# An FFN fused behind attention: first FFN block in two halves from slot 4, a new order within a slot, and the last four tiles' FFN activations kept in SBUF

**Profile.** How to read it: one execution, slowest core, us unless ns; L and a number is a source line. 1 busy time by engine, 2 the same in 40 slices (tenths; PEclk the granted TensorE clock), 3 DMA queues, 4 the chain that set the end, 5 groups by cost and what they waited for, 6 DMA issues and landing times.

```text
span 1656.6 us, 23040 instructions; the slowest of 8 cores (1650.1 to 1656.6 us)
## 1 busy us (share of the span) xinstructions
PE 1500.2 (91%) x7328; PEld 642.8 (39%) x7328; DVE 814.2 (49%) x1522; ACT 683.2 (41%) x1145; POOL 128.7 (8%) x132
## 2 busy tenths in 40 slices
PE   2567789999999988999999999997999999999998
PEld 0222234444444433344444444333444444444443
DVE  2566666556666655556665566531023333333333
ACT  1334556666666644566666666652300000000000
POOL 2011101010110101110010101100000000000000
PEclk8678889999999999999999999999999999999999
DMA  9942112214343352212122121247165245424421
GB/s 186 173 101 77 39 51 90 90 64 111 106 127 103 93 125 76 103 65 77 64 88 91 64 77 64 82 160 267 64 223 177 98 156 179 177 97 158 176 78 47
DMA packets 36788, 184.06 MB, mean 111 GB/s; under 512 B 4112, under 2 KB 4128, under 8 KB 33216
## 3 DMA queue, kind: packets, MB, share of 16 engines
q1 hardware_dynamic: 32400, 117.98, 19.9%
q0 software_dynamic: 4272, 64.60, 15.6%
HBM read 138.00 MB, written 75.50 MB: 129 GB/s over the span
## 4 chain that ended last, share of the span: by engine, by line
PE 82%; ACT 5%; DVE 4%; issue 3%; DMA 3%; ACTq 2%; DVEq 1%; POOL 1%; POOLq 0%; SPq 0%
PE FB L454 24%; PE YS L511 13%; PE SS L511 13%; PE DQ L373 7%; PE YS L417 5%; PE DK L363 4%; PE DK L431 4%; PE SS L396 4%; PE DQ L431 3%; ACT sb_hst L563 3%; PE DQ L454 2%; ACT sb_E L546 2%; DMA sb_wq<-wq 2%; ACTq L521 1%; PE FB L440 1%
## 5 line engine op out<-in xcount | busy, mean ns | idle before, releaser
L454 PE MATMUL FB<-sb_ln3T,sb_w 128*128 128x512 bf16 x1856 | 441.6, 381 | 19.6 <-ACT sb_hst L563 17.1
L546 ACT ACTIVATE sb_E<-SS 128x1024 bf16<-128x1024 f32 x280 | 286.2, 1022 | 112.0 <-PE SS L396 102.0
L454 PEld LDWEIGHTS FB<-sb_ln3T,sb_w 128*128 128x128 bf16 x1856 | 175.6, 98 | 237.5 <-issue 39.8
L563 ACT ACTIVATE sb_hst<-FB,sb_b1f 128x512 bf16<-128x512 f32 x232 | 159.4, 687 | 258.7 <-PE FB L454 248.6
L520 ACT ACTIVATE sb_st<-sb_st,sb_epsc 128x1 f32<-128x1 f32 x128 | 37.0, 289 | 444.3 <-DVE sb_st L790 425.6
L417 PE MATMUL YS<-sb_E,sb_VR 128*128 128x512 bf16 x560 | 159.2, 385 | 5.3 <-DVE sb_yT L695 5.1
L373 PE MATMUL DQ<-sb_wq,sb_lnT 128*128 128x512 bf16 x512 | 124.9, 388 | 8.2 <-DMA sb_wq<-wq 8.2
L396 PE MATMUL SS<-sb_qT,sb_KT 64*128 64x512 bf16 x560 | 112.6, 398 | 19.0 <-ACT sb_E L546 19.0
L785 DVE TENSOR_TENSOR sb_w<-SS,sb_w 128x512 f32<-128x512 f32 x32 | 22.1, 691 | 203.2 <-PE SS L511 114.4
L643 DVE TENSOR_REDUCE sb_st<-sb_sq 128x8 f32<-128x512 bf16 (+1 forms) x96 | 57.0, 593 | 114.0 <-ACT sb_sq L533 114.0
L511 PE MATMUL SS<-sb_w,sb_hb 128*128 128x512 bf16 x512 | 111.8, 379 | 0.0
(11 more groups left out here) (78 smaller groups left out, 1465.4 us busy)
## 6 DMA issues: line engine op xcount, KB each, us to landing
hs<-sb_hst SPq DMA_DIRECT2D x64, 512.0 KB, 3.0
sb_xa<-x SPq DMA_DIRECT2D x32, 512.0 KB, 4.7
sb_xr<-x SPq DMA_DIRECT2D x32, 512.0 KB, 5.4
x1s<-sb_xr SPq DMA_DIRECT2D x32, 512.0 KB, 3.7
sb_hb<-hs POOLq DMA_DIRECT2D x4, 4096.0 KB, 17.4
sb_w<-hs POOLq DMA_DIRECT2D x4, 4096.0 KB, 17.0
sb_w<-x1s SPq DMA_DIRECT2D x32, 512.0 KB, 4.1
y<-sb_w SPq DMA_DIRECT2D x32, 512.0 KB, 2.9
```

The lines of the kernel that those rows point to most:

```text
L454: ins = e.matmul(f_bank(f)[:, :], w1[:, off:off + 128], ln3T[sup % 2][:, c * 512:(c + 1) * 512], start=(c == 0), stop=(c == 7))
L546: e.activation(E[n % 4][:, :], SS[:, :], AF.Exp, scale=0.125).then_inc(S["a_exp"], 1)
L563: e.activation(hst[b % 2][:, (f % 4) * 512:(f % 4) * 512 + 512], f_bank(f)[:, :], AF.Relu, bias=b1f[:, m:m + 1]).then_inc(S["a_f"], 1)
```

**Starting point.**

| what | value |
|---|---|
| time, median of 3 runs | 1660.67 us |
| time of the profiled execution | 1658.14 us |
| span of its slowest core | 1656.6 us (cores from 1650.1) |
| TensorE (PE) busy | 1500.2 us, 91% |
| VectorE (DVE) busy | 814.2 us, 49% |
| ScalarE (ACT) busy | 683.2 us, 41% |
| GpSimd (POOL) busy | 128.7 us, 8% |
| first FFN matmul into FB (L454) | 1856 matmuls, 441.6 us |
| PE share of the chain that ended last | 82% |

**Task.**

```python
def attn(x, Wq, Wkv, Wproj):
    q = (x @ Wq.T).reshape(B, T, H, d).transpose(0, 2, 1, 3)
    k, v = jnp.split(x @ Wkv.T, 2, axis=2)      # each to (B, KV, T, d)
    q = q / (jnp.linalg.norm(q, axis=-1, keepdims=True) + EPS)
    k = k / (jnp.linalg.norm(k, axis=-1, keepdims=True) + EPS)
    q = q * cos + rotate_half(q) * sin
    k = k * cos + rotate_half(k) * sin
    k, v = jnp.repeat(k, 4, axis=1), jnp.repeat(v, 4, axis=1)
    mask = (cols <= rows) & (cols > rows - 512)
    scores = jnp.where(mask, jnp.einsum('bhqd,bhkd->bhqk', q, k) / 8, -jnp.inf)
    y = jnp.einsum('bhqk,bhkd->bhqd', jax.nn.softmax(scores, axis=-1), v)
    return y.transpose(0, 2, 1, 3).reshape(B, T, C) @ Wproj.T

def ffn(x, w1, b1, w2, b2):
    h = jax.nn.relu(jnp.einsum('bsd,dw->bsw', x, w1) + b1)
    return jnp.einsum('bsw,wd->bsd', h, w2) + b2

x = x + layernorm(attn(layernorm(x), Wq, Wkv, Wproj))
x = x + layernorm(ffn(layernorm(x), w1, b1, w2, b2))
```

**Patch.** F_POS gives the positions of a slot that hold an FFN group. The first block (32 groups' worth) is now computed for two tiles at a time, with two sets of FFN columns per group (16 matmuls of 256 columns in place of 8 of 512), in slots 4 to 9 with 5, 5, 5, 5, 6 and 6 groups; from slot 10 on, the groups lie eight to a slot as before, at other positions. The transposes of ln3 move to position 6 and from FB to DQ1 (for the last two tiles, to SS). On ScalarE, recips stands before exps at its position, and rstd_of(3) moves to the next slot; on VectorE, y_out stands ahead of the other work of its position, and ln3_stats moves to position 9. The last 32 groups are written by the Relu straight into hb0; the second stage starts with their four tiles and reads seven blocks back.

```diff
@@
 POSITIONS = 10
-F_POS = (1, 2, 3, 4, 5, 6, 8, 9)
+F_POS = (0, 1, 3, 4, 5, 7, 8, 9)
 F_LAG = 6
+F_EARLY = {4: (0, 4, 7, 8, 9), 5: (0, 4, 7, 8, 9), 6: (0, 4, 7, 8, 9), 7: (0, 4, 7, 8, 9),
+           8: (0, 2, 4, 7, 8, 9), 9: (0, 2, 4, 7, 8, 9)}
+F_EARLY_AT = [(i, p) for i in sorted(F_EARLY) for p in F_EARLY[i]]
 W2_SLOT = 10
 NF = NTILES * 8
+F_KEPT = NF - 32
+ORDER = list(range(NTILES - 4, NTILES)) + list(range(NTILES - 4))
 def chunks_of(i):
@@
         DQ1 = ps("DQ1", [128, 512])
         FB = ps("FB", [128, 512])
         t12 = DQ1[:, :].bitcast(BF16)
-        t3 = FB[:, :].bitcast(BF16)
+        t3_ss = SS[:, 0:512].bitcast(BF16)
+        def t3_bank(j):
+            return t12 if j + 2 < NTILES else t3_ss
         S = {s: ctx.enter_context(nc.semaphore(s)) for s in SEMS}
@@
         def f_of(i, p):
-            if i < F_LAG or p not in F_POS:
+            if (i, p) in F_EARLY_AT:
+                return F_EARLY_AT.index((i, p))
+            if i < F_LAG + 4 or p not in F_POS:
                 return None
             return 8 * (i - F_LAG) + F_POS.index(p)
-        def groups_until(i, p):
-            return 8 * (i - F_LAG) + sum(q < p for q in F_POS) if i >= F_LAG else 0
         F_TWO = 8 * (NTILES - F_LAG)
@@
             def spill_h(b):
                 e.wait_ge(S["a_f"], 4 * b + 4)
                 sup, part = b // 8, b % 8
-                e.dma_start(out=h_d[sup, :, part * 2048:(part + 1) * 2048],
-                            in_=hst[b % 2][:]).then_inc(S[f"d_h{b % 2}"], 16)
+                if sup == 0:
+                    half, part = b // 4, b % 4
+                    dst = h_d[0].rearrange("p (m t) -> p m t", m=MFF)
+                    e.dma_start(out=dst[:, part * 8:part * 8 + 8, half * 256:half * 256 + 256],
+                                in_=hst[b % 2][:].rearrange("p (m t) -> p m t", m=8)).then_inc(S[f"d_h{b % 2}"], 16)
+                else:
+                    e.dma_start(out=h_d[sup, :, part * 2048:(part + 1) * 2048],
+                                in_=hst[b % 2][:]).then_inc(S[f"d_h{b % 2}"], 16)
             load_xa(0)
             load_xa(1)
@@
                     load_xa(i + 2)
                 if i < NTILES:
                     load_xr(i)
-                if i >= F_LAG:
+                if F_LAG + 4 <= i < F_LAG + NTILES - 4:
                     spill_h(2 * (i - F_LAG))
+                elif i < F_LAG + 4:
+                    for f in range(sum(at < (i, 0) for at in F_EARLY_AT), sum(at < (i + 1, 0) for at in F_EARLY_AT)):
+                        if f % 4 == 3:
+                            spill_h(f // 4)
                 if 1 <= i <= NTILES:
                     store_x1(i - 1)
-                if i >= F_LAG:
+                if F_LAG + 4 <= i < F_LAG + NTILES - 4:
                     spill_h(2 * (i - F_LAG) + 1)
             def load_x1(j):
                 if j >= 3:
                     e.wait_ge(S["v_out"], j - 2)
-                e.dma_start(out=x1r[j % 3], in_=x1_d[j]).then_inc(S[f"d_x1{j % 3}"], 16)
+                e.dma_start(out=x1r[j % 3], in_=x1_d[ORDER[j]]).then_inc(S[f"d_x1{j % 3}"], 16)
             for p in range(3):
                 e.wait_ge(S[f"d_x1w{p}"], 16 * ((NTILES + 2 - p) // 3))
...
@@
                     w2_part(2)
                     w2_part(3)
-            def load_h(b):
-                sup_done = 16 * (4 * (b + 1))
+            def load_h(q):
+                sup = q - 1
+                sup_done = 16 * (4 * (sup + 1))
                 e.wait_ge(S["d_h0"], sup_done)
                 e.wait_ge(S["d_h1"], sup_done)
-                if b == 1:
+                if q == 1:
                     e.wait_ge(S["p_f"], NF)
-                if b >= 2:
-                    e.wait_ge(S["p_ff"], 8 * (b - 1))
-                e.dma_start(out=hb[b % 2], in_=h_d[b]).then_inc(S[f"d_hb{b % 2}"], 16)
-            for b in range(NSUPER):
-                load_h(b)
+                else:
+                    e.wait_ge(S["p_ff"], 8 * (q - 1))
+                e.dma_start(out=hb[q % 2], in_=h_d[sup]).then_inc(S[f"d_hb{q % 2}"], 16)
+            for q in range(1, NSUPER):
+                load_h(q)
             e.wait_ge(S["d_hb1"], 16 * (NSUPER // 2))
@@
             def t2(j, part):
                 if part == 0:
                     e.wait_ge(S["v_rope"], j + 1)
+                    if j >= 3:
+                        e.wait_ge(S["v_t3"], j - 2)
                     cols = (0, 1, 2, 3, 8, 9)
                 else:
                     e.wait_ge(S["v_t2"], 2 * j + 1)
@@
                                    start=(c == 0), stop=(c == 7))
                 ins.then_inc(S["p_pj"], 1)
-            def t3_out(j, groups):
+            def t3_out(j):
                 e.wait_ge(S["g_ln3"], j + 1)
-                if groups > 0:
-                    e.wait_ge(S["a_f"], groups)
+                if j + 2 < NTILES:
+                    e.wait_ge(S["v_qkn"], 3 * min(j + 4, NTILES))
+                    e.wait_ge(S["v_t2"], 2 * min(j + 3, NTILES))
+                else:
+                    e.wait_ge(S["a_exp"], STEP0[NTILES])
+                    e.wait_ge(S["v_t3"], j)
+                t3 = t3_bank(j)
                 for c in range(8):
                     ins = e.transpose(t3[:, c * 128:(c + 1) * 128], ln3[:, c * 128:(c + 1) * 128], ident[:])
                 ins.then_inc(S["p_t3"], 1)
-            def ffn1(f, turned):
+            def ffn1(f):
                 sup, m = f // 32, f % 32
                 if f == 0:
                     e.wait_ge(S["d_w1"], 64)
-                e.wait_ge(S["v_t3"], turned)
+                e.wait_ge(S["v_t3"], 4 * (sup + 1) if f >= 32 else 2 * (f // 16 + 1))
                 if f == F_TWO + 1:
                     e.wait_ge(S["v_t2"], 2 * NTILES)
                 if f > 0:
                     e.wait_ge(S["a_f"], f if f <= F_TWO else f - 1)
-                for c in range(8):
-                    off = (c * 8 + m // 4) * 512 + (m % 4) * 128
-                    ins = e.matmul(f_bank(f)[:, :], w1[:, off:off + 128], ln3T[sup % 2][:, c * 512:(c + 1) * 512],
-                                   start=(c == 0), stop=(c == 7))
+                if f < 32:
+                    for u in range(2):
+                        m = 2 * (f % 16) + u
+                        for c in range(8):
+                            off = (c * 8 + m // 4) * 512 + (m % 4) * 128
+                            o = c * 512 + f // 16 * 256
+                            ins = e.matmul(FB[:, u * 256:u * 256 + 256], w1[:, off:off + 128],
+                                           ln3T[0][:, o:o + 256], start=(c == 0), stop=(c == 7))
+                else:
+                    for c in range(8):
+                        off = (c * 8 + m // 4) * 512 + (m % 4) * 128
+                        ins = e.matmul(f_bank(f)[:, :], w1[:, off:off + 128], ln3T[sup % 2][:, c * 512:(c + 1) * 512],
+                                       start=(c == 0), stop=(c == 7))
                 ins.then_inc(S["p_f"], 1)
             def piece(i, p):
@@
                         kv(j)
                     if p in (2, 3):
                         q(j, p - 2)
-                if p == 7 and 2 <= i <= NTILES + 1:
-                    t3_out(i - 2, groups_until(i, p))
+                if p == 6 and 2 <= i <= NTILES + 1:
+                    t3_out(i - 2)
                 if p in (5, 6) and 1 <= i <= NTILES:
                     proj(i - 1, p - 5)
                 if p in (7, 9) and j < NTILES:
                     t2(j, (p - 7) // 2)
                 f = f_of(i, p)
                 if f is not None:
-                    ffn1(f, max(min(i - 1 if p >= 7 else i - 2, NTILES), 0))
+                    ffn1(f)
             e.wait_ge(S["d_c"], 48)
             e.wait_ge(S["d_wkv"], 16)
@@
             e.wait_ge(S["d_w2"], 64)
             for j in range(NTILES):
                 b = j // 4
-                e.wait_ge(S[f"d_hb{b % 2}"], 16 * (b // 2 + 1))
+                if j == 0:
+                    e.wait_ge(S["a_f"], NF)
+                if b >= 1:
+                    e.wait_ge(S[f"d_hb{b % 2}"], 16 * ((b + 1) // 2))
                 for half in range(2):
                     if j >= 2:
                         e.wait_ge(S["v_z"], 2 * (j - 2) + half + 1)
@@
                 b = f // 4
                 m = f % 32
                 e.wait_ge(S["p_f"], f + 1)
-                if f % 4 == 0 and b >= 2:
+                if f % 4 == 0 and 2 <= b < F_KEPT // 4:
                     e.wait_ge(S[f"d_h{b % 2}"], 16 * (b // 2))
-                e.activation(hst[b % 2][:, (f % 4) * 512:(f % 4) * 512 + 512], f_bank(f)[:, :], AF.Relu,
-                             bias=b1f[:, m:m + 1]).then_inc(S["a_f"], 1)
+                o = (f % 4) * 512
+                if f < 32:
+                    for u in range(2):
+                        m = 2 * (f % 16) + u
+                        ins = e.activation(hst[b % 2][:, o + u * 256:o + u * 256 + 256], FB[:, u * 256:u * 256 + 256],
+                                           AF.Relu, bias=b1f[:, m:m + 1])
```

(26 more changed lines are left out.)

**Estimate beforehand.** The prediction took TensorE to bound the stage where the change acts. Its terms summed as 1660.7 - 12 - 14 + 12, about 1647 us, with a range of 1618 to 1666 us.

**After the run.** Slower: a run takes 1.6% more time than it did.

The changed kernel takes 1686.22 us (median of 4 runs) beside 1660.52 us before: a ratio of 1.0157, 95% interval 1.0137 to 1.0177. It is slower by 25.7 us, where 1647 us had been forecast.

The account below looks back on a forecast made before the run.

Parts of the forecast that it names:

- The wait in a full slot: Transposes of q and k wait for VectorE's ln3 copy behind y_out: some 2.4 us new waits for 1.4 us removed.
- the third term: New instruction order and shared DQ1: up to 1 us lost in each of 22 full slots; 12 us slower entered.
- The first term: Ten FFN groups moved into slots 4 and 5 fill idle time there, relieving slots 6 to 9: 12 us faster.
- The second term: Last 32 groups no longer wait for a spill buffer, h block 0 not loaded; idle time and clock: 14 us faster.
- The slow way that the prediction named: New wait costs 2.4 us a slot, few old waits go, slots 4 and 5 grow: time ends near 1675 us.

**Why the prediction was wrong.**

The main cause of the slower kernel: the transposes of q and k share a PSUM bank with those of ln3, and the copy that frees the bank stood on VectorE behind y_out, which waits for ScalarE. From slot 10 to the start of slot 30 TensorE stood idle there in 17 of 20 slots, for 29.0 us in all (1.70 us in a usual one), and in twelve of them its granted clock then fell, to 0.95 over the slot. With this copy alone moved ahead of y_out, the kernel took 1621.6 us in place of 1686.2, and 2.3% less than before the change.

- **The wait in a full slot was foreseen and sized rightly, with some luck in the sum.** The prediction laid recips, y_out and the copy end to end, as about 5 us, and found some 2.4 us of new waits for 1.4 us removed. The trace has 0.78 + 1.70 = 2.48 us new for 1.22 us removed at those places. The durations that the prediction names add up to 3.89 us only; from the start of recips to the end of the copy the trace has 4.89 us, because a mask of 0.69 us also stands ahead of the copy and there are gaps between the instructions.
- **The step that failed: the third term counted only idle time.** It took "up to 1 us lost in each of 22 full slots", entered 12 us in case VectorE got through sooner, and let TensorE go on at full speed behind the wait. From slot 10 to the start of slot 30 the changed kernel lost 34.3 us: 16.9 us are more idle time, and 17.5 us are the same matmuls running slower, which the sum had at nothing. In a full slot that lost 2.99 us, 1.72 were of this kind: behind the wait an FFN group took 3.09 us and not 1.89, and four value matmuls 1.55 us and not 1.03. With useless matmuls computed in the time of the wait, the full slot's clock stayed at 1.00, and the kernel took 1662.6 us, 23.6 us less than with TensorE idle.
- **The Trainium skill**, in "TensorE: Matmul & The Clock Gate", section "A second HAM failure mode: psum-queue depth-cycling", describes a TensorE that is idle for short moments between groups of matmuls and swings between its two clock levels, paying for each return. The traces agree: a granted clock of 0.50 for 3 us behind the wait, 1.00 in a full slot with the wait filled or removed.
- **The first term had the wrong sign, because of the same wait and the same clock.** Groups moved into slots 4 and 5 were to bring 12 us by filling idle time, and the new wait was counted for the full slots alone. It stands in slots 4 to 9 as well (2.02 us in each, and 0.50 us at the scores), with the clock at 0.90 to 0.95 in five of the six and 1.00 in the last, and these slots took 206.7 us in place of 199.8. With the copy ahead of y_out they took 192.1 us: the idea was worth 7.7 us, less than the 12 forecast, once the wait was gone.
- **The second term held in the main.** Keeping the last 32 groups' outputs was to bring 14 us; alone in the kernel before it brought 10.75.
- **The order of recips and exps did not matter by itself.** With recips and y_out in their old places and the bank still shared, the kernel took 1621.7 us, as with the copy moved: the 13.8 us for which the scores waited became 9.9 us of the value matmuls waiting for y_out.
- **The range**, 1618 to 1666 us, was too narrow on the slow side. The slow way that the prediction named, about 1675 us, had the right wait and early slots that grow, but again no clock; it fell 11 us short. That the time stayed within 2% of the kernel before, to which the prediction gave 0.69, is no credit to its sum: the first and third of its three terms were 19 and 22 us too low.

**What to carry to other kernels.**

When two uses share a PSUM bank, the instruction that empties it sets when the other use may start: put it on its engine ahead of anything that waits for a third engine. (Whether a bank of its own for the ln3 transposes would have done as well was not tried.) A new wait on the engine that bounds the stage costs its length and, where the granted clock falls behind it, more: here 1.70 us of wait and 1.72 us of clock in a slot of 34 us. So price it by the slot's length and clock together, and try whether useless work in its place makes the kernel faster. The Trainium skill, in "Perfetto Trace Analysis", section "Optimization Strategy", reads a gap that comes back at the same place as a possible lack of SBUF or PSUM: the gap of 1.70 us did come from a bank with two users, but it went with the order on VectorE changed and no more memory.

**What the runs showed of the hardware that was not expected.**

Waits of nearly the same length did not always bring the clock down. In the changed kernel, from slot 10 to the start of slot 30, the transposes of q and k waited 1.70 or 1.71 us in 16 slots. The FFN group behind the wait took 2.82 to 3.54 us in twelve of them and 1.89 us in four, and 1.89 us also behind one wait of 1.78 us:

```profile
462.30 0.49 PE L410 MATMUL DQ<-sb_ident,sb_qr 128*128 128x128 bf16 x6 [1.70 <-DVE sb_ln3T L775]
462.67 3.09 PE L495 MATMUL FB<-sb_ln3T,sb_w 128*128 128x512 bf16 x8
...
499.45 0.49 PE L410 MATMUL DQ<-sb_ident,sb_qr 128*128 128x128 bf16 x6 [1.71 <-DVE sb_ln3T L775]
499.79 1.89 PE L495 MATMUL FB<-sb_ln3T,sb_w 128*128 128x512 bf16 x8
```

The slot around the second pair took 35.44 us (472.76 to 508.20) at a clock of 1.00: the 34.16 us of a full slot in the kernel before plus the 1.25 us of waits, and just what a slot took with the wait filled by useless matmuls. The 0.78 us wait of the scores alone, with the copy moved ahead of y_out, left the clock at 1.00 from slot 10 to the start of slot 30. Six waits of 1.04 or 1.05 us for the copy, left in slots 4 to 9 with recips and y_out in their old places, left the FFN group behind them at 1.91 us, which it also takes without a wait. In the same kernel a wait of 2.32 us for y_out was followed by eight matmuls of the q projection in 2.88 us and not 1.90, so the slower clock does not hang on that bank or that copy. Why five slots escaped is open; no run was made for it.
